# Cross attention with a low-rank expert layer: the group loop written out, and the end of the attention rearranged

### Which function is being tuned?

```python
# bsz = 2, q_len = 512, hidden = 1024, kv_len = 1024 + 512
kv = concatenate([context, latents], axis=1)
q, k, v = latents @ Wq, kv @ Wk, kv @ Wv          # heads of 128
scores = einsum('bhgqd,bhkd->bhgqk', rms_norm(q), rms_norm(k)) * scale
out = einsum('bhgqk,bhkd->bhgqd', softmax(scores), v)
x = x + out.reshape(bsz, q_len, 4096) @ Wo
# then: x + experts(layernorm(x))
scores = xf @ Wr.T;  gates = softmax(top_k(scores, 16))
out = einsum('nkr,kdr->nd', einsum('nd,krd->nkr', xf, A) * G, B) * 2.0
```

### Which lines change?

The loops over the groups become Python loops, so that all passes are written out. In the last pass the first batch's output product keeps its places through unit 4; the units 5 to 7 then take three slots each, with four matmuls in a slot, in slots 15 to 23. The layer norm of the first two token tiles moves to slots 25 and 27, its transposes to 32 and 33; the third and fourth stand between the second batch's units (norm at 34 and 41, transposes at 46 and 52). It writes to a free part of `pt16` instead of `rows`. And for the last head, ScalarE makes the high operands that GpSimd made.

```diff
+    PACKED = 5
...
+        NP = 3 * GRP
+        WO_SLOTS, END_SLOTS = {}, {}
...
+        END_SLOTS.update({s: p for s, p in WO_SLOTS.items() if p[0] and (p[1], p[2]) < (0, PACKED)})
+        at_slot = 1 + max(END_SLOTS)
+        for u in range(PACKED, N_WO):
+            for z in range(0, NP, NP // 3):
+                END_SLOTS[at_slot] = (1, 0, u, z, z + NP // 3)
+                at_slot += 1
+        PACKED_END = at_slot
+        END_SLOTS.update({s: p for s, p in WO_SLOTS.items() if p[0] and p[1] == NB - 1})
...
-        NORM_AT = {W0 - 1: 0, W0 + 1: 1, W0 + 3: 2, W0 + 5: 3}
-        SPREAD_AT = {W0: 0, W0 + 2: 1, W0 + 4: 2, W0 + 6: 3}
+        NORM_AT = {PACKED_END + 1: 0, PACKED_END + 3: 1, W0: 2, W0 + UNIT + 1: 3}
+        SPREAD_AT = {W0 - 2: 0, W0 - 1: 1, W0 + 2 * UNIT: 2, W0 + 3 * UNIT: 3}
+        yn = pt16[:, 0, 0:8, :].rearrange("p t q -> p (t q)").bitcast(F32).rearrange("p (r d) -> p r d", r=2)
...
+        def shared(k, y):
+
+            return last_units(k) and y >= -KT
...
# on every engine (sp, pool, pe, act, dve):
             run(0)
-            with pool.Fori(1, KVH) as k:
+            for k in range(1, KVH + 1):
                 run(k)
-            run(KVH)
...
# GpSimd
-                        nc.gpsimd.tensor_scalar(pt_hi[:, y % 2, :], pt16[:, n % 2, j, :], 1.0, 1.0,
-                                                ALU.mult, ALU.mult).then_inc(s_chi, 1)
+                        if not shared(k, y):
+                            nc.gpsimd.tensor_scalar(pt_hi[:, y % 2, :], pt16[:, n % 2, j, :], 1.0, 1.0,
+                                                    ALU.mult, ALU.mult).then_inc(s_chi, 1)
...
# TensorE
                         pe.wait_ge(s_clo, tiles(k, y))
+                        if shared(k, y):
+                            pe.wait_ge(s_chi, tiles(k, y))
...
# ScalarE
+                    y = s - LAG_C
+                    if exists(k, y) and shared(k, y):
+                        n, j = y // KT, y % KT
+                        if j == 0:
+                            for t in range(n * QT + QT - 2, n * QT + QT):
+                                act.wait_ge(s_thi[t % 2], turned(k, t))
+                        act.wait_ge(s_pv, tiles(k, y - 2))
+                        nc.scalar.activation(pt_hi[:, y % 2, :], pt16[:, n % 2, j, :], ACT.Copy).then_inc(s_chi, 1)
                     fetch(k, s)
                     if last_units(k) and s in NORM_AT:
                         norm.norm_scalar(act, NORM_AT[s])
...
# VectorE
                         if NORM_AT[s] == 0:
-                            dve.wait_ge(s_clo, tiles(k, -1))
+                            dve.wait_ge(s_clo, tiles(k, -KT - 1))
                             dve.wait_ge(s_add, units(k, -N_WO - 1))
-                        norm.norm_vector(dve, NORM_AT[s], stage)
+                        norm.norm_vector(dve, NORM_AT[s], yn)
```

More of the change, by code:

```diff
@@ L826, in at @@
             return y // step if y % step == 0 and exists(k, y) else None
-        WO_SLOTS = {}
+        NP = 3 * GRP
+        WO_SLOTS, END_SLOTS = {}, {}
         for b in range(NB):
@@ L832, in attention @@
                     raw = WO_FROM + b * HALF + u * UNIT + c
-                    WO_SLOTS[raw % BODY] = (raw // BODY, b, u, c)
+                    WO_SLOTS[raw % BODY] = (raw // BODY, b, u, sum(PARTS[:c]), sum(PARTS[:c + 1]))
+        END_SLOTS.update({s: p for s, p in WO_SLOTS.items() if p[0] and (p[1], p[2]) < (0, PACKED)})
[6 more added lines that the diff above has]
+        END_SLOTS.update({s: p for s, p in WO_SLOTS.items() if p[0] and p[1] == NB - 1})
         def wo_part(k, s):
-            if s not in WO_SLOTS:
-                return None
-            back, b, u, c = WO_SLOTS[s]
-            if isinstance(k, int) and (k == 0 and back or k == KVH and not back):
+            places = END_SLOTS if isinstance(k, int) and k == KVH else WO_SLOTS
+            if s not in places:
+                return None
+            back, b, u, z0, z1 = places[s]
+            if isinstance(k, int) and k == 0 and back:
                 return None
-            return (b * N_WO + u) - back * NB * N_WO, b, u, c
+            return (b * N_WO + u) - back * NB * N_WO, b, u, z0, z1
         LAST = WO_FROM + HALF + (N_WO - 1) * UNIT + len(PARTS) - 1 - BODY
         W0 = WO_FROM + HALF - BODY
-        NORM_AT = {W0 - 1: 0, W0 + 1: 1, W0 + 3: 2, W0 + 5: 3}
-        SPREAD_AT = {W0: 0, W0 + 2: 1, W0 + 4: 2, W0 + 6: 3}
+        NORM_AT = {PACKED_END + 1: 0, PACKED_END + 3: 1, W0: 2, W0 + UNIT + 1: 3}
+        SPREAD_AT = {W0 - 2: 0, W0 - 1: 1, W0 + 2 * UNIT: 2, W0 + 3 * UNIT: 3}
+        yn = pt16[:, 0, 0:8, :].rearrange("p t q -> p (t q)").bitcast(F32).rearrange("p (r d) -> p r d", r=2)
         def last_units(k):
@@ L905, in _ @@
             run(0)
-            with sp.Fori(1, KVH) as k:
+            for k in range(1, KVH + 1):
                 run(k)
-            run(KVH)
             sp.wait_ge(s_clo, tiles(KVH, -1))
@@ L986, in run @@
                     if wo_part(k, s):
-                        v, b, u, c = wo_part(k, s)
-                        if c == 0:
+                        v, b, u, z0, z1 = wo_part(k, s)
+                        if z0 == 0:
                             if u == 0:
@@ L998, in run @@
                         qs, ws = slice(u % GRP * P, (u % GRP + 1) * P), slice(u // GRP * CW, (u // GRP + 1) * CW)
-                        for z in range(sum(PARTS[:c]), sum(PARTS[:c + 1])):
+                        for z in range(z0, z1):
                             h = z // 3
@@ L1002, in run @@
                             last = nc.tensor.matmul(wo_bank(k, b, u), o_half[:, qs], w_half[:, h, ws],
-                                                    start=z == 0, stop=z == 3 * GRP - 1)
-                        if c == len(PARTS) - 1:
+                                                    start=z == 0, stop=z == NP - 1)
+                        if z1 == NP:
                             last.then_inc(s_wo, 1)
@@ L1018, in run @@
                     if last_units(k) and s in SPREAD_AT:
-                        norm.spread_tensor(pe, SPREAD_AT[s], stage, ps_s[:, 0, 0:2, :])
+                        norm.spread_tensor(pe, SPREAD_AT[s], yn, ps_s[:, 0, 0:2, :])
             run(0)
-            with pe.Fori(1, KVH) as k:
+            for k in range(1, KVH + 1):
                 run(k)
-            run(KVH)
         @block.scalar
@@ L1103, in _ @@
             run(0)
-            with act.Fori(1, KVH) as k:
+            for k in range(1, KVH + 1):
                 run(k)
-            run(KVH)
         @block.vector
@@ L1168, in _ @@
             run(0)
-            with dve.Fori(1, KVH) as k:
+            for k in range(1, KVH + 1):
                 run(k)
-            run(KVH)
 def experts(nc, a_t, b_r, acc, ident, stage, hgw, arena_b, norm, s_wr, out):
```

### What does the profiler show before the change?

The page is one execution under the profiler, slowest core; times in us unless marked ns, Lnnn a source line. Parts: engine busy times, 40 slices in busy tenths (PEclk is TensorE's granted clock), DMA queues, the critical chain, the costliest instruction groups (busy, mean ns, idle before and its releaser), DMA issues. The chain is left out here.

```text
span 2725.9 us, 41177 instructions
## 1 busy us (share of the span) xinstructions
PE 2609.6 (96%) x11392; PEld 2098.1 (77%) x11392; DVE 1623.4 (60%) x2785; ACT 1211.1 (44%) x1896; POOL 1522.0 (56%) x1872
## 2 busy tenths in 40 slices
PE   7999999899999978999999999999999999997999
PEld 5888888688888856787778777877877777775777
DVE  6421244542124467787777777777877777773642
ACT  3211122221112256666666666666666666661210
POOL 5110555521055417868778778677786787782511
PEclk9999999999999989999999999999999999998999
DMA  6443555544355679999999999999998999990411
GB/s 208 137 133 95 163 177 176 186 148 132 93 160 170 210 184 211 214 197 223 193 204 215 204 198 207 200 221 199 198 224 190 206 212 201 209 178 21 142 51 39
DMA packets 1084548, 472.16 MB, mean 173 GB/s; under 512 B 817088, under 2 KB 1005504, under 8 KB 1084352
## 3 DMA queue, kind: packets, MB, share of 16 engines
q1 hardware_dynamic: 859808, 285.55, 50.6%
q10 hardware_dynamic: 224544, 184.60, 22.1%
HBM read 180.62 MB, written 88.08 MB: 99 GB/s over the span
## 5 line engine op out<-in xcount | busy, mean ns | idle before, releaser
L933 POOL TENSOR_SCALAR arena_a<-pt 128x512 fp32r<-128x512 f16 x768 | 476.5, 620 | 411.2 <-PE ps_o L53 307.4
L1126 DVE TENSOR_REDUCE mx<-ps_s 128x1 f32<-128x512 f32 x768 | 526.8, 688 | 265.0 <-PE ps_s L53 244.8
L1118 DVE SCALAR_TENSOR_TENSOR rows<-ps_s,ri,rows 128x512 f16<-128x512 f32 (+1 forms) x512 | 519.5, 1015 | 46.9 <-ACT rows L1087 33.9
L1077 ACT ACTIVATE ps_s<-ps_s,nm 128x1536 f32<-128x1536 f32 x256 | 387.9, 1515 | 331.9 <-DVE nm L1155 331.9
L1087 ACT ACTIVATE rows<-ps_s,ri 128x512 f16<-128x512 f32 (+1 forms) x512 | 433.1, 898 | 132.5 <-DVE ri L1136 132.5
L935 POOL TENSOR_SCALAR arena_b<-pt 128x512 fp32r<-128x512 f16 x768 | 476.5, 620 | 0.0
L217 POOL TENSOR_SCALAR w_hi<-stage_a 128x2048 fp32r<-128x2048 f32 x46 | 90.1, 1959 | 561.5 <-PE ps_u L53 522.5
L51 PE MATMUL ps_s<-arena_a,arena_b 128*128 128x512 f32 x768 | 312.5, 407 | 31.4 <-DVE rows L1118 25.4
L51 PE MATMUL ps_o<-arena_a 128*128 128x512 f32 x768 | 306.6, 399 | 27.1 <-POOL arena_b L935 27.0
L51 PE MATMUL ps_u<-w_hi,kvx_hi 128*128 128x512 f32 x768 | 306.6, 399 | 2.8 <-DVE e_lo L513 2.8
L53 PE MATMUL ps_s<-arena_a,arena_b 128*128 128x512 f32 x768 | 305.8, 398 | 0.0
(11 more groups left out here) (146 smaller groups left out, 4426.2 us busy)
## 6 DMA issues: line engine op xcount, KB each, us to landing
stage_a<-in_w_kvq SPq DMA_DIRECT2D x48, 1024.0 KB, 5.7
q_hi_s<-e_hi ACTq DMA_DIRECT2D x64, 256.0 KB, 2.4
q_lo_s<-e_lo ACTq DMA_DIRECT2D x64, 256.0 KB, 2.8
w_raw<-in_wo ACTq DMA_DIRECT2D x64, 256.0 KB, 4.0
arena_b<-q_hi_s ACTq DMA_DIRECT2D x62, 256.0 KB, 3.2
arena_b<-q_lo_s ACTq DMA_DIRECT2D x62, 256.0 KB, 3.5
k_hi_s<-e_hi ACTq DMA_DIRECT2D x48, 256.0 KB, 2.4
k_lo_s<-e_lo ACTq DMA_DIRECT2D x48, 256.0 KB, 2.8
```

Source lines behind the costliest of these rows:

```text
L933: nc.gpsimd.tensor_scalar(pt_hi[:, y % 2, :], pt16[:, n % 2, j, :], 1.0, 1.0, ALU.mult, ALU.mult).then_inc(s_chi, 1)
L1077: nc.scalar.activation(whole, whole, ACT.Exp, bias=nm[:, t % 2:t % 2 + 1], accum_out=rs[:, t % 2, 0:1]).then_inc(s_exp, 1)
L1118: nc.vector.scalar_tensor_tensor(p16[:, t % 2, 1, part.start * CW:part.stop * CW], ps_s[:, t % 2, part, :].rearrange("p c q -> p (c q)"), ...
L1126: nc.vector.reduce_max(mx[:, t % 2, i:i + 1], ps_s[:, t % 2, chunks(t // QT, t % QT)[i], :], AX.X)\
```

### How fast was the old version?

| what | value |
|---|---|
| median of 3 runs | 2735.35 us |
| the profiled execution | 2727.74 us, span 2725.9 us |
| TensorE busy | 2609.6 us, 96% of the span |
| GpSimd busy | 1522.0 us, 56% |
| VectorE busy | 1623.4 us, 60% |
| ScalarE busy | 1211.1 us, 44% |
| TensorE busy from 1270 to 1440 us (inside the loop) | 165.75 of 170 us, granted clock 0.99 |
| TensorE busy from 2430 to 2460 us | 26.26 of 30 us, granted clock 0.94 |
| TensorE busy from 2460 to 2490 us | 21.81 of 30 us, granted clock 0.81 |
| TensorE busy from 2490 to 2510 us | 16.96 of 20 us, granted clock 0.78 |

### Did it help?

New time over old: 0.9879, so faster.

The changed kernel takes 2700.11 us (median of 6 runs, 2695.98 to 2702.66) beside 2731.44 us of the kernel before on the same chips (median of 6): a ratio of 0.9879, 95% interval 0.9861 to 0.9896, or about 33 us less by the ratio and 31.3 us by the medians.

What follows compares the result with a forecast made beforehand. TensorE was taken to bound the attention, so only its idle time and lost clock could be won: 12.8 us in the loop plus 14 us in the last pass, 27 us off 2735.35, gives 2708 us, range 2698 to 2722.

Steps and rivals of the forecast that it cites:

- The loop's term: Ends of the passes: TensorE's waits for GpSimd's operands, about 2.1 us each, vanish when written out; 12.8 us off.
- The pause: Ends of the passes: GpSimd stands 2.62 us awaiting only its next instruction, more than its two buffers cover.
- The last pass's term: Last pass: some 13 us of gaps go, several us return with the clock, less new stalls; 14 us net.
- two forecast new stalls: Last pass: some 3 us behind ScalarE's wait for norm statistics, about 2 us of second transposes awaiting banks.
- several us: Last pass: time expected back from the clock, near 0.8 around the transposes, beside some 13 us of gaps.
- the 1.33 us: Last pass: time taken for eight transposes at full speed, where they took 1.97 us at a clock near 0.8.
- The denser units: Last pass: they fill TensorE's 1.98 us gap before the last head's first product with the values.
- ScalarE's share of the operands: Last head: ScalarE, waiting in order for statistics of norms 0 and 1, costs TensorE some 3 us of stalls.
- The way to the other side: Written-out passes: instruction fetches beside busy DMA stall 5 us per pass, seven times, giving 2743 us; slower 0.03.

Runs made afterwards that it cites:

- that end alone: The changed kernel with its five group loops put back as loops, the last pass keeping the change, against the kernel before: 2718.79 us, ratio 0.9943.

### Why was the prediction right, and which of its terms was too small?

The change brings about 33 us by the ratio of the timed runs (0.9879, interval 0.9861 to 0.9896; 2700.11 us after). Two independent causes make it up. First, at the end of each pass of the loop GpSimd and VectorE stood 2.6 and 3.0 us with nothing to wait for but their next instruction; TensorE ran out of work for 2.1 us and at four of six ends then ran at half clock; written out, the passes follow one another without those pauses. With the loops alone written out the ratio is 0.9924, 20.8 us. Second, in the last pass TensorE waited for the layer norm four times, 9.2 us in all, and ran at a granted clock of 0.77 around it; the norms now run beside other matmuls. With that end alone the ratio is 0.9943, 15.6 us.

- **The total.** 2708 us were predicted, from 2698 to 2722, as the sum of 12.8 us for the loop and 14 us for the last pass. 2700.11 us lies inside. Both terms were too small, the loop's by the most.
- **The loop's term was mis-sized.** It took TensorE's waits for GpSimd, 12.8 us over six ends, as the whole cost of the pauses; with the loops alone written out the kernel gained 20.8 us. A stretch of four additions of the output product that holds an end of a pass took 49.94 us with the loop and 45.52 us without. Of these 4.4 us, 2.2 are idle time and 1.5 are the clock: after a wait of 2.12 us at one end, eight matmuls came 0.43 us apart instead of 0.23, at 1.2 GHz, and the two ends of six without such slow matmuls took 48.42 and 48.44 us. The prediction gave the last pass its clock back, but not the loop, where a mean clock of 0.99 hid it.
- **That one trace comes near the 12.8 us is luck.** In the changed kernel's own trace the loop is 13.8 us shorter (1107.14 to 1093.38 us). In three other traces of kernels with the same written-out loops it takes 1083.55 to 1088.21 us. What the ends win is 17.9 us in the changed kernel's trace; between the ends it loses 4.2 us net to waits that the prediction did not have.
- **The pause was put on the wrong engine, or on one too few.** The prediction named GpSimd. With GpSimd's loop alone written out the gain is 7.4 us by the ratio (interval 1.4 to 13.4), VectorE's pause of 2.9 us is still there, and TensorE's waits for VectorE rise from 12.4 to 19.1 us. With GpSimd's and VectorE's written out it is 31.7 us. The trace of before had both pauses: 15.6 us of GpSimd and 17.9 us of VectorE in six places each. The prediction used only the first.
- **The last pass's term held, in size and kind.** 14 us were predicted; the traces show 16.6 us less (69.04 to 52.44) from the addition of unit 4 of the first batch's output product to the last addition of the pass. Of the waits for the norm, 9.2 us, none is left. The two forecast new stalls came in about the forecast size: 2.4 us for ScalarE's operands (3 predicted) and 1.85 us at the second transposes (2 predicted). But of the 2.4 us only the second wait, 1.41 us, comes as forecast from ScalarE's wait for the statistics of a norm (1.79 us); the first, 1.01 us, follows a table load of 1.28 us that the prediction did not have. With the clock back, the same 129 records take 7.5 us less busy time; the prediction said "several us". Eight transposes take 1.03 us at a clock of 1.00, so the 1.33 us that it took for their full speed was not that.
- **The denser units do not win by filling a gap.** The prediction credited them (three units of the first batch's output product, packed into nine slots) with the wait of 1.98 us ahead of the last head. That wait is gone, and yet the stretch from the addition of unit 4 to the end of the last head's product takes 24.41 us in both kernels: in place of 2.3 us of waits for GpSimd's operands TensorE waits 2.4 us there for ScalarE's and 0.2 us for GpSimd's. With the norms put back to their old places, and the denser units kept, the kernel takes 2711.0 us, as with the loops alone (2711.48 us). What the denser units do is let the norms begin: the first batch's last addition comes 15.7 us after that of unit 4, 24.5 us before, and the first norm starts right behind it (2453.65 us, after the add of 2452.86 us). Whether a looser packing would have been early enough was not tried.
- **ScalarE's share of the operands costs about what was priced and gains about 1 us.** With GpSimd making all of them again the kernel takes 2700.94 us, ratio 0.9876, the same within the noise; in the traces the stretch from the addition of unit 4 to the last one takes 53.47 us without the share and 52.44 with it.
- **The way to the other side did not come.** A written-out program might have stalled on its instructions for 5 us at every pass, a figure that no trace had shown. Its instruction queues moved 2.20 MB against 2.02 MB with the loops, and the pauses of GpSimd went from 15.6 to 0.2 us. A smaller cost of another kind is there, and lies in the transfers (below).

### What carries over to other kernels?

Where a hardware loop's body runs on engines that feed a saturated one, look at the idle time at the end of each pass on every feeding engine, not on the first that the wait names: here VectorE's pause was as long as GpSimd's, and removing one handed the wait to the other. Price an idle gap of TensorE with the matmuls after it, since they can run at half clock: an end of a pass with a gap of 2.1 us cost 2.9 us where the clock held and 4.4 us where it fell. And at the end of a stage, first move the latency chain (a norm with its transposes) beside work that doesn't need it; packing matmuls and sharing conversions around it moved next to nothing as long as the chain stayed, though the packing is what freed the chain to move.

### What did the runs show of the hardware that was not expected?

- The pause at the end of a pass is 2.6 us on GpSimd and 3.0 us on VectorE, the same in all six places. The Trainium skill, "Advanced Engine Details and Errata", section Control Flow Timing, gives about 108 ns for a compare-and-branch. By that figure a jump alone would cost 0.1 us; the pauses measured here are some 25 times that, so a pause is far more than one branch. The loops moved nearly as many bytes of instructions as the written-out program (2.02 and 2.20 MB), so the loops spared few of these bytes; that the fetch is what the engines wait for at the jump was not shown.
- Writing out all five loops is not better than writing out two. In all four kernels with all five written out TensorE waits 3.0 to 3.3 us for keys at the first end of a pass, and that stretch takes 48.8 to 49.9 us; with only GpSimd's and VectorE's written out there is no such wait and it takes 45.5 us. In the changed kernel two of the four key transfers of that place took 8.7 us each to land, where the other two took 4.1 and 4.4 us, and all four of one pass later 3.3 to 4.2 us. The intervals of the two-loop kernel (0.9862 to 0.9906) and of the one with the five loops alone (0.9904 to 0.9944) barely overlap. Why those transfers are late is open, and the new last pass with only two loops written out was not tried.
- The first root of the norms costs ScalarE an activation table load of 1.28 us; in the changed kernel it falls between two conversions of the last head that TensorE needs (it begins at 2454.89 us, and TensorE's wait of 1.01 us ends at 2457.05 us). Before, it ran while ScalarE had nothing else to do. The Trainium skill, "ScalarE: Activation LUTs", section What ACT_TABLE_LOAD costs, states about 1283 ns for the load itself, and the trace agrees. The about 1380 ns of a drain that the section adds to each switch do not show here: the root starts 0.02 us after the load's end.
